# Transformer layer on one core: two inverse buffers, an earlier request for the sums of group 2, and the turn and upper half of group 0 one slot sooner

### Which function is being tuned?

```python
scores = einsum('bhqd,bhkd->bhqk', q, k) / sqrt(16)
scores = scores * decay_mask                  # sum of two powers of |i - j| per head
out = softmax(scores) @ v                     # per head
x = x + out @ Wo.T + bo
h = relu(layernorm(x) @ quantize(W1).T + b1)  # quantize: -1, 0 or 1
x = x + h @ quantize(W2).T + b2
```

### What was edited?

Z_SLOT and SPLIT_SLOT go from 26 and 27 to 25 and 26. The loads of the sums of group 2 are issued in the last step, ahead of the load of x of group 2, instead of after the step. The inverse has two buffers with a semaphore each. The scratch b2_rest becomes a view of the builder's tile decayed.

```diff
--- before.py
+++ after.py
@@ -631,7 +631,7 @@
 W_TURNS = 8
 TOTAL_BANK = RING - 1
 INVERT_SLOTS = (9, 10)
-ATTN_SLOT, TOTAL_SLOT, ROOT_SLOT, Z_SLOT, SPLIT_SLOT = 22, 23, 24, 26, 27
+ATTN_SLOT, TOTAL_SLOT, ROOT_SLOT, Z_SLOT, SPLIT_SLOT = 22, 23, 24, 25, 26
 W_SLOT = SLOTS - 5
 
 
@@ -722,12 +722,12 @@
         result = builder.table[:].rearrange("p (u t e) -> p u t e", u=2, t=TILES)
         p_sums_in = sb("p_sums_in", [P, 2, 2, PART])
         p_sums = sb("p_sums", [P, PART])
-        inv = sb("inv", [P, PART])
+        inv = sb("inv", [P, 2, PART])
         stats = sb("stats2", [P, TILES, 6])
         mv = sb("mv2", [P, TILES, 2])
         rstd = sb("rstd2", [P, TILES])
         b2_part = sb("b2_part", [P, 2, EMBED], F16)
-        b2_rest = sb("b2_rest", [P, EMBED])
+        b2_rest = builder.decayed[:, 0, 0:EMBED]
         b2_rows = sb("b2_rows", [P, EMBED], F16)
         pick = sb("pick", [P, P], F16)
         attn = ring[:, 0:2].rearrange("p b (t e) -> p (b t) e", e=EMBED)
@@ -789,7 +789,8 @@
         up_done, up_taken, h_lo_ready = sem("up_done"), sem("up_taken"), sem("h_lo_ready")
         down_done, result_ready = sem("down_done"), sem("result_ready")
         p_sums_loaded = [sem(f"p_sums_loaded{u}") for u in range(2)]
-        p_sums_added, inv_ready, inv_stored = sem("p_sums_added"), sem("inv_ready"), sem("inv_stored")
+        p_sums_added, inv_ready = sem("p_sums_added"), sem("inv_ready")
+        inv_stored = [sem(f"inv_stored{u}") for u in range(2)]
         inv_in = [sem(f"inv_in{u}") for u in range(2)]
         b2_step, b2_ready = sem("b2_step"), sem("b2_ready")
         LAG = 2
@@ -896,13 +897,13 @@
 
             def store_inverse(g):
                 sp.wait_ge(inv_ready, g + 1)
-                sp.dma_start(scr["inv"][g], inv[:]).then_inc(inv_stored, QUADS)
+                sp.dma_start(scr["inv"][g], inv[:, g % 2]).then_inc(inv_stored[g % 2], QUADS)
 
             def spread_inverse(g):
                 u = g % 2
                 if g >= 2:
                     sp.wait_ge(heads_ready, g - 1)
-                sp.wait_ge(inv_stored, (g + 1) * QUADS)
+                sp.wait_ge(inv_stored[u], (g // 2 + 1) * QUADS)
                 rows = scr["inv"][g].rearrange("(c h j) x -> c h (j x)", c=EC, h=HEADS // EC)
                 for c in range(EC):
                     sp.dma_start(inv_all[u][:, c], rows[c].unsqueeze(0).broadcast_to([HEAD_DIM, HEADS // EC, GROUP])
@@ -1002,13 +1003,13 @@
                         load_q(1, 0, x)
                     store_max_rows(0, 0, turn_taken(3 * UNIT_SLOTS + TURN_SLOT, more, o))
                 if o == STEPS - 1:
+                    load_sums(2)
                     load_x(2)
                     store_inverse(2)
                     spread_inverse(2)
                     store_out(i, UNITS - 1)
 
             for_steps(step)
-            load_sums(2)
             for g in range(GROUPS):
                 if g >= 1:
                     store_result(g - 1)
@@ -1233,11 +1234,11 @@
             def invert(g):
                 u = g % 2
                 dve.wait_ge(p_sums_loaded[u], 2 * QUADS * (g // 2 + 1))
-                if g >= 1:
-                    dve.wait_ge(inv_stored, QUADS * g)
+                if g >= 2:
+                    dve.wait_ge(inv_stored[u], QUADS * (g // 2))
                 nc.vector.tensor_tensor(p_sums[:], p_sums_in[:, u, 0], p_sums_in[:, u, 1], ALU.add).then_inc(p_sums_added, 1)
                 dve.wait_ge(p_sums_added, g + 1)
-                nc.vector.reciprocal(inv[:], p_sums[:]).then_inc(inv_ready, 1)
+                nc.vector.reciprocal(inv[:, u], p_sums[:]).then_inc(inv_ready, 1)
 
             def divide(g):
                 u = g % 2
```

### Where does the old version spend its time?

How to read it: one execution, slowest core, us unless ns; L and a number is a source line. 1 busy time by engine, 2 the same in 40 slices (tenths; PEclk the granted TensorE clock), 3 DMA queues, 4 the chain that set the end, 5 groups by cost and what they waited for, 6 DMA issues and landing times.

```text
span 1828.6 us, 31975 instructions
## 1 busy us (share of the span) xinstructions
PE 1758.2 (96%) x11794; PEld 783.8 (43%) x11794; DVE 1564.7 (86%) x3687; ACT 1325.0 (72%) x1519; POOL 772.9 (42%) x403
## 2 busy tenths in 40 slices
PE   7849999999999999999999999999999999898998
PEld 4513444444444444444444444444444444334666
DVE  6669999999999999999999999999999999775785
ACT  3455777777778787878787878686868787565555
POOL 4005455454636372727281819090918182130110
PEclk9867999999999999999999999999999999999999
DMA  6885655646464646464637373736363744623541
GB/s 207 258 224 140 147 131 118 141 106 145 105 145 105 153 106 153 103 156 91 158 89 160 91 161 86 161 91 158 92 156 95 161 98 115 167 74 85 137 117 35
DMA packets 131528, 238.68 MB, mean 131 GB/s; under 512 B 27264, under 2 KB 64528, under 8 KB 121104
## 3 DMA queue, kind: packets, MB, share of 16 engines
q1 hardware_dynamic: 129152, 235.74, 53.6%
q10 hardware_dynamic: 2144, 0.40, 0.1%
q0 software_dynamic: 80, 0.54, 0.1%
HBM read 71.18 MB, written 40.65 MB: 61 GB/s over the span
## 4 chain that ended last, share of the span: by engine, by line
PE 86%; DVE 4%; ACT 1%; DMA 1%; SPq 1%; issue 1%; ACTq 0%; DVEq 0%
PE ring L1460 28%; PE ring L1413 27%; PE tile L1444 23%; PE tile L1441 3%; PE tile L1500 2%; PE ring L1519 2%; DVE part_max L1205 1%; PE ring L1427 1%; SPq L837 1%; DVE qk L1287 1%; PE ring L1478 1%; DVE z_lo L1283 1%; DMA inv_scratch<-inv 1%; PE ring L1486 0%; ACT z_hi L1127 0%
## 5 line engine op out<-in xcount | busy, mean ns | idle before, releaser
L1167 ACT ACTIVATE probs<-tile 128x1024 f32<-128x1024 f32 x1024 | 1000.4, 1023 | 342.1 <-PE tile L1441 191.4
L1205 DVE TENSOR_REDUCE part_max<-ring 128x1 f32<-128x512 f32 x1536 | 965.8, 684 | 131.0 <-PE ring L1413 129.0
L1413 PE MATMUL ring<-k_stack,q_stack 96*128 96x512 f16 (+2 forms) x3072 | 715.3, 314 | 31.7 <-DMA q_stack<-lo 15.3
L1444 PE MATMUL tile<-q_stack,k_stack 98*128 98x512 f16 (+2 forms) x2560 | 585.8, 326 | 2.9 <-ACT probs L1167 2.7
L1460 PE MATMUL ring<-probs,v_ones 128*32 128x512 f32 x4096 | 547.8, 606 | 0.0
L1413 PEld LDWEIGHTS ring<-k_stack,q_stack 96*128 96x128 f16 x3072 | 263.9, 99 | 533.0 <-DVE part_max L1205 397.4
L1046 POOL TENSOR_TENSOR diag<-diag,row_max 128x1024 f32<-128x1024 f32 x64 | 121.3, 1895 | 662.8 <-DVE row_max L1218 662.8
L1444 PEld LDWEIGHTS tile<-q_stack,k_stack 98*128 98x128 f16 x2560 | 249.9, 98 | 278.8 <-ACT probs L1167 9.1
L1207 DVE TENSOR_REDUCE part_max<-ring 128x1 f32<-128x384 f32 x512 | 280.6, 548 | 8.2 <-PE ring L1413 8.2
L190 POOL TENSOR_TENSOR decayed<-qk,table_in 128x1024 f32<-128x1024 f32 x120 | 282.6, 2360 | 8.1
L204 POOL TENSOR_TENSOR lo<-decayed,hi 128x1024 f16<-128x1024 f32 x120 | 256.1, 2134 | 10.1 <-ACT hi L198 10.1
(11 more groups left out here) (146 smaller groups left out, 947.3 us busy)
## 6 DMA issues: line engine op xcount, KB each, us to landing
q_stack<-hi SPq DMA_DIRECT2D x320, 128.0 KB, 3.8
k_stack<-hi SPq DMA_DIRECT2D x128, 256.0 KB, 4.3
q_stack<-lo SPq DMA_DIRECT2D x160, 128.0 KB, 3.0
table_in<-table_scratch SPq DMA_DIRECT2D x64, 256.0 KB, 8.2
k_stack<-lo SPq DMA_DIRECT2D x64, 256.0 KB, 3.7
out_scratch<-heads_out SPq DMA_DIRECT2D x64, 256.0 KB, 3.2
v_scratch<-v_out SPq DMA_DIRECT2D x8, 1024.0 KB, 6.3
qk<-q_scratch SPq DMA_DIRECT2D x16, 512.0 KB, 5.0
```

The lines of the kernel that those rows point to most:

```text
L1167: nc.scalar.activation(probs[:, t % 4], tile[t % 2][:].rearrange("p a b -> p (a b)"), ACT.Exp, scale=1.0 / (SCALE * SCALE * HEAD_DIM ** 0. ...
L1205: nc.vector.tensor_reduce(out[:, k:k + 1], ring_bank(n), AX.X, ALU.max).then_inc(ring_free, 1)
L1413: last = nc.tensor.matmul(ring[:, n % RING, col:col + width], q_stack[h][0:STACK, q // UNIT_SLOTS, level, q0:q0 + P], k_stack[h][0:STACK, ...
L1444: last = nc.tensor.matmul(out, k_stack[h][:, level, kb * P:(kb + 1) * P], q_stack[h][:, half, level, col:col + width], start=bank not in s ...
```

### How long did it take before?

| | us |
|---|---|
| median of 3 runs (1829.93 to 1840.29) | 1832.07 |
| the profiled execution | 1830.4 |
| its span | 1828.6 |
| TensorE busy | 1758.2 (96%) |
| VectorE busy | 1564.7 (86%) |
| ScalarE busy | 1325.0 (72%) |
| GpSimd busy | 772.9 (42%) |
| mean granted TensorE clock, share of full | 0.975 |

### What was expected?

TensorE was taken to bound the kernel, the change acting where it waits. Terms of 3.5 and 4.7 us sum to 8.2 us less than 1832.07, with the profiled run nearer 1830: 1823 us, range 1818.5 to 1828.5.

### Did it help?

The kernel now needs 1.1% less time.

The kernel took 1812.71 us in the median of 7 runs (1810.08 to 1820.74), against 1832.07 us before, in the median of 7 runs too (1829.93 to 1840.29). The ratio is 0.989, with an interval of 0.987 to 0.991: about 20 us less, where 1823 us, 9 less, was forecast.

A forecast was written before the change was run, and what follows sets the result against it.

The forecast's parts named there:

- the second buffer for the inverse: Inverse of the softmax sums: a second copy removes no wait, each store being long over; no gain was counted.
- the slots: Attention, last step: group 0's turn one slot sooner fills TensorE's idle time; slot 28 starts 3.5 us sooner (3.2 to 4.1).
- the sums of group 2: Start of the feed-forward part: early loads end VectorE's 4.80 us wait and move everything behind it up, 4.7 us.
- The delay in front of the scores: Last step's attention: the turn, moved into TensorE's idle time, makes slot 26 start 0.4 to 1.3 us later.
- The delay of the transfers behind these loads: Queue, last step: four loads hold it 2.44 us, delaying group 2's x and inverse, which have over 20 us to spare.
- The strongest way to slower: Turn holds TensorE at slot 26 for 1.3 us, later waits absorb the gains: 1833.4 us; chance of slower 0.03.

### Why the prediction missed the size

**The main cause was left out: the second buffer for the inverse.** The prediction said that it removes no wait, since each store is long over. That was true in the feed-forward groups, 20 us apart, and only those had been looked at. In the last step the first two inverses are due in neighbouring slots, some 3 us apart, and there the second waited for the store of the first: VectorE idle 7.07 us, TensorE 7.23 us, and half clock for a while behind it. The step that failed is this wait, which the sum put at nothing: its two terms, the slots at 3.5 us and the sums of group 2 at 4.7, measured 5.5 and 5.3 us, and 9.3 us had no term. With the two buffers alone the stretch from the first inverse to the products with Wo took 35.85 us instead of 45.14, 9.3 us less, and the kernel 0.51% less (ratio 0.9949, 0.9931 to 0.9967). That is almost half of the whole gain. It could have been read: the page before lists the store of the inverse, inv_scratch<-inv, with 1% of the chain that ended last, and the diff weakens exactly the wait on it.

**Why the store was slow.** It is 32 KB. It landed after 9.36 us because eight loads of 256 KB had been issued ahead of it on the same queue. With the single buffer kept and only these eight loads put behind the stores, the first store landed in 2.0 us and the wait was gone; the kernel's ratio was 0.9962. The Trainium skill, page "DMA: Bandwidth & Descriptors", section "Queues, rings and completion order", says that each DMA engine takes the descriptors of a queue in the order of its ring and that the count on the semaphore lands only after that engine's earlier writes. The traces agree: 9.36 us for the first store behind the loads, 2.0 us ahead of them.

**The slots, right in kind, too small.** The turn of group 0 one slot sooner was forecast to bring 3.5 us (3.2 to 4.1), by dropping the turn's 1.97 us and the wait of 2.58 us and paying 0.4 to 1.3 us of delay. It brought 5.50 us, and 4.57 alone, with 1.25 us of the wait left. The mis-sized term is the clock: the scores and the products of the slot were counted as long as before, though at 1.95 and 1.94 us they stood at half clock; the slots before them have 1.03 to 1.27 and 1.06 us. With the turn in the idle time the granted clock of the stretch was 1.00 and not 0.90, and TensorE's busy time for the same 194 instructions fell from 29.81 to 27.19 us: 2.6 of the 5.5 us. The other 2.9 us are idle time. The delay in front of the scores was too large as well: they start 4.02 us behind the start of the products before them and not 3.79, so the turn in the idle time cost 0.2 us and not 0.4 to 1.3.

**The sums of group 2, right.** Requested in the last step they were forecast to take away VectorE's 4.80 us of waiting, 4.7 us in all. The feed-forward part is 5.30 us shorter, and 5.4 us with this part alone. VectorE adds the sums 2.98 us behind the start of the part and not 7.87, and TensorE's third pair of down products, for which it had to wait for VectorE before, starts after 10.02 us and not 14.92: both 4.9 us earlier, so the chain of VectorE set the pace as forecast. Where the other 0.4 us went was not isolated. The half clock behind TensorE's own wait of 2.69 us is inside the 4.9 us and not on top of them: busy time fell by 1.74 us, idle time by 3.56.

**The delay of the transfers behind these loads cost nothing**, as forecast, though over 20 us to spare was too much. The reading back of the inverse of group 2 was issued at 1643.23, 15.9 us ahead of its use at 1659.10, and landed about 4 us later. The later arrival of x even helped: GpSimd's addition of the bias to it moved off VectorE's comparison of the second weight matrix, which then took 1.29 us and not 3.20. That is most likely the 0.9 us by which the slots gained more than with their own edit alone.

**The strongest way to slower**, that the turn would hold TensorE and the gains be taken up by later waits, did not come about: no wait of more than 0.4 us stands in the slots behind the turn.

### What carries over to other kernels?

When a change gives a buffer a second copy, list every place where the buffer is written twice in a row, prologue and last step included, and read the idle time ahead of each; a steady loop says nothing about them. A small store that someone waits for belongs ahead of large loads in its queue, and this order was worth nearly as much here as the second buffer (8.5 us of the stretch against 9.3). Look behind every idle time of TensorE that a change removes: where the rows there stand at half clock, their length at full speed elsewhere in the trace gives what else is to be won.

### What did the runs show of the hardware?

- A wait of TensorE can cost more than its length. Behind 7.23 us of idle time the eight products took 1.87 us in the chain instead of 1.00, and behind 2.73 us the scores took 1.95 us instead of 1.03 to 1.27: a granted clock of 0.50, which is 1.2 GHz. Behind 2.58 us at 1656.10 the four matmuls took the 0.38 us of full speed. With the slots alone moved, a shorter wait of 2.46 us was followed by half clock from its second group on (1.05 us, where 0.60 is full speed), so the length of the wait alone did not decide it:

```profile
1672.35 0.64 PE L1519 MATMUL ring<-hi,diag 128*128 128x256 f16 x4 [2.46 <-DVE qk L1287]
1672.79 1.05 PE L1519 MATMUL ring<-hi,qk 128*128 128x256 f16 x4
```

- The landing of a 32 KB store on one queue varied from 1.4 us (eight loads of 256 KB issued right behind it) to 9.36 us (the same loads issued ahead of it).
- VectorE's comparison of 128x2048 numbers took 1.29 us alone and 3.20 us beside an addition of GpSimd that started 1 us ahead of it. The Trainium skill, page "SBUF — State Buffer", section "Who interferes with whom", says that the two engines share a pair of ports, and that a tensor_scalar of VectorE in a two-port mode is held off while GpSimd has them. The trace of the slots alone agrees, though it doesn't show the mode: the comparison ends at 1648.31, 1.08 us after the addition, which is nearly its whole length alone.
